# Small-head attention by pairs of groups: 32-row score matmuls and a mix in 32-column strips, in a twelve-stage decoder kernel

## The chip, the cores and the metric

The kernel runs on one core of one Trainium2 chip. The metric is the device time of one execution in microseconds (us). PE is TensorE, DVE is VectorE, ACT is ScalarE, POOL is GpSimd, SP is SyncE; PEld is TensorE's weight load.

## What is computed

Four decoder layers of three parts each: twelve stages, on an `x` of 8 sequences x 128 tokens x 256 features, all in float32. Three of the stages are attention with small heads:

```python
# stage 1 (L0_xattn, k and v from ctx) and stage 3 (L1_attn, causal)
q = (x @ Wq.T).reshape(b, s, G, GS, HD)      # G=8 groups, GS=4 heads each, HD=8
k = (src @ Wk.T).reshape(b, s, G, HD); v = (src @ Wv.T).reshape(b, s, G, HD)
scores = einsum("bqgjd,bkgd->bgjqk", q, k) / sqrt(HD)   # masked
ctx = einsum("bgjqk,bkgd->bqgjd", softmax(scores), v)
x = x + ctx.reshape(b, s, D) @ Wo.T
# stage 10 (L3_xattn): 8 heads of 16 tokens, attention between features
qk = einsum("bdm,bdn->bmn", qh, kh) * 0.25   # 256 x 256 for a head
x = x + einsum("bmn,bcn->bcm", softmax(qk), vh).reshape(b, c, m)
```

The other nine stages (attention with heads of 128, memory attention, feed-forward parts, a scan) are not touched.

## The kernel before

Each engine has its own instruction list and waits on counting semaphores; `x` stays in SBUF through all stages, and a stage begins when the one before has added its result. Every stage begins with a layer norm: DVE normalizes a sequence, PE turns it into `psum[3 + q]`, ACT copies it to `xnT`. Stages 1, 3 and 10 share `pe_small`, `dve_small`, `act_small` and `pool_small`, a loop over the sequences `b` whose body runs over eight groups `g` (four heads; in stage 10 one head, m in two halves). The first sequence stands ahead of the loop.

For a group in stages 1 and 3, POOL makes `KP` (line 923): the 128 rows of `KB` with all but the 8 rows of a head set to zero, four times over, so that one matmul of 128 rows gives the scores of four heads. PE writes the mask into the bank (L714, bf16) and adds `QB x KP` (L716, 512 columns). DVE takes the maxima (L825) and scales them (L828); ACT does the exponentials, 128 columns at a time, with their sums (L900). PE turns the four blocks (L724) into bank `TP`, DVE copies them (L820), and PE multiplies by the values (L741): the turned probabilities are the weights and 8 value columns stream. The PE order in a group is: `transposed` of three groups ago, `mix` of four groups ago, `scores`. Four score banks and two buffers of turned probabilities hold this. A sequence starts with the projections of q and k (L690) and v (L697), which DVE copies (L808, L816); its end (`invert_sums`, `divide`, turning L751, copy L851, output L759, addition L855) falls into the groups of the next sequence. Stage 10 has no projections and no mask: L709 gives the scores, from 128 rows of `ctxn` and a POOL product (L920), L737 the mix with 16 columns streaming. A float32 matmul is two records in the trace, a transposition one.

## Time and profile before

| | |
|---|---|
| median of 3 runs | 2336.3 us (2334.1 to 2337.26) |
| the profiled execution's own time | 2337.84 us, span 2336.0 us |
| stage 1, first projection to last addition | 338.1 to 526.4 us |
| stage 3 | 690.2 to 877.7 us |
| stage 10, first scores to last addition | 1964.0 to 2118.0 us |
| mean granted TensorE clock | 0.94 of 2.4 GHz |

The span is what the instructions cover; 1.8 us of the execution's time lie outside it. A row gives the start in us, the duration in us, engine, line and operation, and the output and input tiles. `x4` says how many records are merged in it. `128*128` is the part of PE's array that a matmul uses, rows by columns. Matmuls are pipelined, so what one costs is read from the start of it to the start of the next. What stands in brackets is idle time of the engine and what ended it.

### The profile page before, as it was taken

How to read it: one execution, taken by the hardware profiler on the slowest of the kernel's cores; microseconds unless marked ns; L12 is line 12 of the kernel's file. 1: busy time of each engine (PE TensorE's matmuls, PEld its weight loads, DVE VectorE, ACT ScalarE, POOL GpSimd, SP SyncE). 2: the span in 40 equal slices, each digit the busy share in tenths (PEclk: the TensorE clock that was granted, in tenths of full speed). 3: DMA queues.
4: the chain of work that ended last, by engine and by line, in shares of the span. 5: the costliest groups of instructions: out<-in, count | busy, mean ns of one | idle time of the engine just before them, and what ended most of it. 6: DMA issues, size and time to landing. Idle time of an engine off the chain costs nothing.

```text
span 2336.0 us, 37188 instructions
## 1 busy us (share of the span) xinstructions
PE 2111.3 (90%) x11885; PEld 1729.8 (74%) x11885; DVE 1165.1 (50%) x2430; ACT 806.3 (35%) x2857; POOL 567.9 (24%) x583
## 2 busy tenths in 40 slices
PE   7999979996989995998899989999879966998997
PEld 6999967774657773555888878989769945886674
DVE  4444556665236665554456534444331155676443
ACT  2222235554126553222455522222223313553221
POOL 0111133452013330110334311111012201221672
PEclk9999989996999996999999989999779986998999
DMA  9000010000020000102000030000045542000233
GB/s 291 1 0 0 1 42 0 0 0 1 0 92 1 0 0 14 41 27 110 35 0 0 0 144 1 0 0 1 21 155 181 181 170 67 0 0 19 88 103 113
DMA packets 38298, 111.02 MB, mean 48 GB/s; under 512 B 7214, under 2 KB 20726, under 8 KB 32118
## 3 DMA queue, kind: packets, MB, share of 16 engines
q1 hardware_dynamic: 31494, 91.55, 11.3%
q0 software_dynamic: 6720, 18.36, 2.4%
q8 instruction: 51, 0.84, 0.2%
q14 instruction: 33, 0.27, 0.0%
HBM read 97.57 MB, written 12.32 MB: 47 GB/s over the span
## 4 chain that ended last, share of the span: by engine, by line
PE 83%; DVE 7%; issue 5%; POOL 2%; ACT 1%; DMA 1%; DVEq 0%; POOLq 0%; ACTq 0%; SPq 0%
PE bank L414 11%; PE bank L471 7%; PE bank L423 5%; PE bank L1327 5%; PE bank L716 5%; PE bank L460 4%; PE bank L741 4%; PE bank L1480 4%; PE bank L1491 3%; PE bank L436 3%; PE bank L724 3%; PE bank L1827 2%; PE bank L709 2%; PE bank L1231 2%; PE bank L1306 2%
## 5 line engine op out<-in xcount | busy, mean ns | idle before, releaser
L900 ACT ACTIVATE work<-bank,work 128x128 f32<-128x128 f32 (+1 forms) x640 | 240.3, 387 | 223.0 <-DVE work L828 223.0
L368 POOL TENSOR_TENSOR work<-work,small 128x512 f32<-128x512 f32 x98 | 101.9, 1039 | 653.5 <-DVE small L362 653.5
L414 PE MATMUL bank<-work,arena_a 128*128 128x256 f32 x1024 | 236.5, 385 | 3.1 <-issue 2.4
L414 PEld LDWEIGHTS bank<-work,arena_a 128*128 128x128 f32 x1024 | 197.8, 194 | 31.4 <-issue 2.8
L356 ACT ACTIVATE work<-bank,small 128x128 f32<-128x128 f32 x392 | 138.4, 365 | 168.1 <-DVE small L349 168.1
L599 ACT ACTIVATE work<-bank 128x512 f32<-128x512 f32 x96 | 57.3, 597 | 399.2 <-PE bank L460 399.2
L825 DVE TENSOR_REDUCE work<-bank 128x4 f32<-128x512 f32 (+1 forms) x192 | 132.8, 691 | 122.7 <-PE bank L716 87.2
L923 POOL TENSOR_TENSOR work<-work,heads 128x512 f32<-128x512 f32 x128 | 132.3, 1039 | 212.4 <-PE bank L716 114.0
L724 PEld LDWEIGHTS bank<-ident,work 128*128 128x128 f32 x768 | 94.3, 142 | 75.8 <-issue 55.4
L820 DVE COPY work<-bank 128x512 f32<-128x512 f32 x192 | 130.1, 678 | 4.9 <-PE bank L724 4.9
L716 PE MATMUL bank<-work 128*128 128x512 f32 x256 | 130.6, 591 | 0.0
L900 ACT ACTIVATION_READ_ACCUMULATOR work<-bank,work 128x1 f32 x640 | 129.7, 203 | 0.0
L471 PE MATMUL bank<-arena_a,work 128*128 128x256 f32 x512 | 127.4, 393 | 1.4 <-ACT work L599 1.4
L741 PEld LDWEIGHTS bank<-work 128*128 128x128 f32 x1024 | 124.4, 192 | 0.2
L724 PE MATMUL bank<-ident,work 128*128 128x128 f32 x768 | 116.2, 274 | 7.4 <-DVE work L820 6.7
L741 PE MATMUL bank<-work 128*128 128x8 f32 x1024 | 122.7, 246 | 0.0
L460 PE MATMUL bank<-work 128*128 128x128 f32 x768 | 106.3, 282 | 17.9 <-issue 14.0
L423 PE MATMUL bank<-arena_a,work 128*128 128x256 f32 x512 | 121.1, 379 | 0.0
L460 PEld LDWEIGHTS bank<-work 128*128 128x128 f32 x768 | 100.1, 195 | 27.3 <-issue 24.1
L1327 PE MATMUL bank<-xnT,arena_a 128*128 128x512 f32 x256 | 115.0, 593 | 0.7 <-ACT xnT L308 0.7
L321 PE MATMUL bank<-ident,work 128*128 128x128 f32 x144 | 33.0, 421 | 86.3 <-DVE work L296 86.1
L346 DVE TENSOR_REDUCE small<-bank 128x4 f32<-128x512 f32 x98 | 67.6, 690 | 86.3 <-PE bank L436 78.8
(341 smaller groups left out, 4225.6 us busy)
## 6 DMA issues: line engine op xcount, KB each, us to landing
arena_a<-in_fc SPq DMA_DIRECT2D x23, 1028.0 KB, 4.8
arena_b<-in_fc SPq DMA_DIRECT2D x8, 1024.0 KB, 13.1
arena_a<-pairs SPq DMA_DIRECT2D x24, 256.0 KB, 5.1
arena_a<-in_w13e SPq DMA_DIRECT2D x4, 1408.0 KB
arena_a<-in_codes SPq DMA_DIRECT2D x8, 384.0 KB, 3.1
arena_a<-in_scales SPq DMA_DIRECT2D x8, 384.0 KB, 3.7
arena_b<-in_w2e SPq DMA_DIRECT2D x2, 1408.0 KB
arena_a<-in_wq SPq DMA_DIRECT2D x4, 512.0 KB, 9.5
```

Of the source, the lines that this page charges most:

```text
L356: last = act.activation(PR[:, r, cols], SC[r][:, cols], ACT.Exp, bias=smax[:, r, j:j + 1], scale=scale, accum_out=(sums[:, r, j:j + 1] if ...
L414: last = pe.matmul(PJ[n][:, j * nt:(j + 1) * nt], w[:, k, h * P:(h + 1) * P], v[:, k, :], start=(k == 0), stop=(k == DC - 1))
L423: last = pe.matmul(PJ[2][:, t * nv:(t + 1) * nv], src[:, k, t * P:(t + 1) * P], c.wv[:, k, g * nv:(g + 1) * nv], start=(k == 0), stop=(k = ...
L460: mm = pe.matmul(ZP[:, j * P:(j + 1) * P], vals, PT[:, j, :], start=True, stop=True)
L471: mm = pe.matmul(OP[:, t * DM:(t + 1) * DM], ZS[:, part:part + P], c.wo[:, c.nh * g + j, :], start=(j == 0), stop=(j == c.nh - 1))
L716: pe.matmul(SC4[g % 4][:, :], QB[:, g // 4, :], KP[:, g % 2, :], start=False, stop=True).then_inc(scores_ready.sem, 1)
L724: last = pe.transpose(TP[:, j * P:(j + 1) * P], PR4[:, g % 4, j * P:(j + 1) * P], ident[:, :])
L741: last = pe.matmul(ZP[:, h * 8:h * 8 + 8], PT2[g % 2][:, j, :], VB[:, g * 8:g * 8 + 8], start=True, stop=True)
L825: dve.tensor_reduce(nmax4[:, r, 0:nh], SC4[r][:, :].rearrange("p (j t) -> p j t", j=nh), AX, ALU.max, negate=True).then_inc(dve_own, V.up())
L900: last = act.activation(PR4[:, g % 4, cols], SC4[g % 4][:, cols], ACT.Exp, bias=smax4[:, g % 4, j:j + 1], scale=scale, accum_out=sums32[:, ...
L923: pool.tensor_tensor(KP[:, g % 2, :].rearrange("p (j t) -> p j t", j=4), KB[:, g // 4, :].unsqueeze(1).to_broadcast([P, 4, P]), heads8[:, ...
L1327: last = pe.matmul(bank[:, :], c.up[r](g, f, k), xnT[:, k, h * 512:(h + 1) * 512], start=(k == 0), stop=(k == DC - 1))
```

## The change

Stages 1 and 3 go to `pe_heads`, `dve_heads`, `act_heads`, `pool_heads`, stage 10 to `pe_chan` and its companions. All of it is unrolled over the sequences, and a unit `u` is now a pair of groups, four for a sequence.

- Scores: `KP` is made once for four groups (`heads4`, by head inside a strip of 32 rows), two POOL products for a sequence where there were eight. A group's scores take the 32 rows that hold it (`QB[rows]`, `KP[rows]`), two adjoining strips for a unit, into two banks. The scale is put into q. In stage 10 `parity` masks every other head and two units share a mask.
- DVE takes the maxima of a unit in one reduction of 1024 columns, with no scaling after it, and copies eight turned blocks in one copy of 1024.
- Mix: zero-padded values (`VX`, `CX`, 32 columns) are now the weights, the turned probabilities stream (128 columns, 256 in stage 10), and the result comes out turned, in strips of 32 PSUM partitions. Sixteen matmuls for half a sequence in stages 1 and 3, eight in stage 10.
- The inverted sums are spread over the features, turned by PE (`pe_sums_turned`), copied by ACT, and multiplied in `divide`. The turning of the result and its copy are gone, in stage 10 the turning moves to the sums.
- The bias of stage 1 is added by POOL, the layer norm of stages 1 and 3 uses banks 0 to 3, and PE doesn't wait for all of it before the first projection.
- The order on PE: scores of unit u+2, turning of unit u, then by place: 0: second mix of the last sequence and its sums; 1: `project_qk` of the next; 2: output of the last, first mix; 3: `project_v` of the next.

```diff
-        psum = [ctx.enter_context(nc.psum_tensor(f"bank{i}", [P, 512], F32)) for i in range(8)]
+        banks = ctx.enter_context(nc.psum_tensor("bank", [P, 4096], F32))
+        psum = [banks[:, 512 * i:512 * (i + 1)] for i in range(8)]
...
+        def norm_bank(s, q):
+            return psum[q if s in (1, 3) else 3 + q]
...
+        SCP = [banks[:, 1024 * r:1024 * (r + 1)] for r in range(2)]
+        TPP, PJQ, MX = banks[:, 2048:3072], psum[6], psum[7]
+        PRP = [work[:, 1024 * r:1024 * (r + 1)] for r in range(2)]
...
+        def pe_transposed(u, ring):
+            pe.wait_ge(exp_done.sem, exp_done.at(u + 1))
+            pe.wait_ge(probsT_done.sem, probsT_done.at(u))
+            for j in range(8):
+                last = pe.transpose(TPP[:, j * P:(j + 1) * P], ring(u, j), ident[:, :])
+            last.then_inc(probsT_ready.sem, 1)
+
+        def pe_sums_turned(b):
+            pe.wait_ge(recip_ready.sem, recip_ready.at(b + 1))
+            for m in range(2):
+                last = pe.transpose(PJQ[:, m * P:(m + 1) * P], RS[:, m * P:(m + 1) * P], ident[:, :])
...
+        def dve_maxima(u, n):
+            dve.wait_ge(scores_ready.sem, scores_ready.at(u + 1))
+            dve.tensor_reduce(nmaxp[u % 2][:, 0:n], SCP[u % 2].rearrange("p (j t) -> p j t", j=n), AX, ALU.max,
+                              negate=True).then_inc(max_ready.sem, 1)
+
+        def dve_copy_transposed(u, ring):
+            dve.wait_ge(probsT_ready.sem, probsT_ready.at(u + 1))
+            dve.tensor_copy(ring[u % 4], TPP).then_inc(probsT_done.sem, 1)
+
+        def act_sums_turned(b):
+            act.wait_ge(aux_ready.sem, aux_ready.at(b + 1))
+            act.activation(RT_, PJQ[:, 0:DM], ACT.Copy).then_inc(aux_done.sem, 1)
...
+            def scores(u):
+                b, half = u // 4, u // 2 % 2
+                pe.wait_ge(kpad_ready.sem, kpad_ready.at(u // 2 + 1))
+                pe.wait_ge(exp_done.sem, exp_done.at(u - 1))
+                if u < 2:
+                    pe.wait_ge(xnt_done.sem, xnt_done.at(B))
+                mask = causal16[:, :].unsqueeze(1) if c.causal else mask16[:, b:b + 1, :]
+                for i in range(2):
+                    pe.matmul(SCP[u % 2][:, 512 * i:512 * (i + 1)].rearrange("p (j t) -> p j t", j=4), ident16[:, :],
+                              mask.to_broadcast([P, 4, P]), start=True, stop=False)
+                for i in range(2):
+                    rows = slice(32 * (2 * (u % 2) + i), 32 * (2 * (u % 2) + i) + 32)
+                    last = pe.matmul(SCP[u % 2][:, 512 * i:512 * (i + 1)], QB[rows, half, :], KP[rows, half, :],
+                                     start=False, stop=True)
+                last.then_inc(scores_ready.sem, 1)
+
+            def mix(b, half):
+                pe.wait_ge(probsT_done.sem, probsT_done.at(4 * b + 2 * half + 2))
+                pe.wait_ge(proj_done.sem, proj_done.at(3 * b + 3))
+                if half == 0:
+                    pe.wait_ge(mix_done.sem, mix_done.at(b))
+                    pe.wait_ge(out_done.sem, out_done.at(b))
+                for j in range(4):
+                    for q in range(4):
+                        pt = PTH[(2 * half + q // 2) % 4]
+                        last = pe.matmul(MX[32 * q:32 * q + 32, half * P:(half + 1) * P], VX[b % 2][:, 4 * half + q, j, :],
+                                         pt[:, 512 * (q % 2) + j * P:512 * (q % 2) + (j + 1) * P],
+                                         start=(j == 0), stop=(j == 3), skip_group_check=True)
+                last.then_inc(mix_ready.sem, 1)
...
+            pe.wait_ge(loaded[c.w], 16 * c.nw)
+            project_qk(0)
+            project_v(0)
+            scores(0)
+            scores(1)
+            for u in range(NU):
+                b, p = divmod(u, 4)
+                if u + 2 < NU:
+                    scores(u + 2)
+                pe_transposed(u, lambda u, j: PRP[u % 2][:, j * P:(j + 1) * P])
+                if p == 0 and b:
+                    mix(b - 1, 1)
+                    pe_sums_turned(b - 1)
+                if p == 1 and b + 1 < B:
+                    project_qk(b + 1)
+                if p == 2:
+                    if b:
+                        output(b - 1)
+                    mix(b, 0)
+                if p == 3 and b + 1 < B:
+                    project_v(b + 1)
+            mix(B - 1, 1)
+            pe_sums_turned(B - 1)
+            output(B - 1)
...
+            def invert_sums(b):
+                dve.wait_ge(exp_done.sem, exp_done.at(4 * b + 4))
+                dve.wait_ge(aux_ready.sem, aux_ready.at(b))
+                dve.reciprocal(RS.rearrange("p (h d) -> p h d", h=32), sumsp[b % 2].unsqueeze(2).to_broadcast([P, 32, 8])
+                               ).then_inc(recip_ready.sem, 1)
+
+            def divide(b):
+                dve.wait_ge(mix_ready.sem, mix_ready.at(2 * b + 2))
+                dve.wait_ge(aux_done.sem, aux_done.at(b + 1))
+                dve.wait_ge(out_ready.sem, out_ready.at(b))
+                dve.tensor_tensor(ZT, MX[:, 0:DM].rearrange("p (c t) -> p c t", c=2),
+                                  RT_.rearrange("p (c t) -> p c t", c=2), ALU.mult).then_inc(mix_done.sem, 1)
...
+            dve_maxima(0, 8)
+            dve_maxima(1, 8)
+            for u in range(NU):
+                b, p = divmod(u, 4)
+                if u + 2 < NU:
+                    dve_maxima(u + 2, 8)
+                dve_copy_transposed(u, PTH)
+                if p == 1:
+                    if b + 1 < B:
+                        copy_qk(b + 1)
+                    if b:
+                        divide(b - 1)
+                if p == 2 and b:
+                    add_out(b - 1)
+                if p == 3:
+                    if b + 1 < B:
+                        copy_v(b + 1)
+                    invert_sums(b)
+            divide(B - 1)
+            add_out(B - 1)
+
...
+        def pool_heads(s, c):
+            for r in range(2):
+                pool.memset(VX[r], 0.0).then_inc(pool_own, G.up())
+            pool.wait_ge(pool_own, G.now())
+            pool.sem_inc(spread_ready, 1)
+            for b in range(B):
+                if b == 1 and c.bo is not None:
+                    pool.wait_ge(xn_ready.sem, xn_ready.at(B))
+                    pool.tensor_tensor(x[:, :, :], x[:, :, :], c.bo.unsqueeze(1).to_broadcast([P, B, DM]), ALU.add
+                                       ).then_inc(bias_in, 1)
+                for half in range(2):
+                    pool.wait_ge(proj_done.sem, proj_done.at(3 * b + 2))
+                    pool.tensor_tensor(KP[:, half, :].rearrange("p (j t) -> p j t", j=4),
+                                       KB[:, half, :].unsqueeze(1).to_broadcast([P, 4, P]),
+                                       heads4[:, :].unsqueeze(2).to_broadcast([P, 4, P]), ALU.mult).then_inc(kpad_ready.sem, 1)
...
+        def pe_chan(s):
+            def scores(u):
+                b, e = u // 4, u // 2 % 2
+                pe.wait_ge(kpad_ready.sem, kpad_ready.at(u // 2 + 1))
+                pe.wait_ge(exp_done.sem, exp_done.at(u - 1))
+                for m in range(2):
+                    for i in range(2):
+                        q = 2 * (u % 2) + i
+                        rows = slice(32 * q, 32 * q + 32)
+                        last = pe.matmul(SCP[u % 2][:, 512 * i + DM * m:512 * i + DM * (m + 1)],
+                                         KP[rows, e, m * P:(m + 1) * P], ctxn[rows, b, :], start=True, stop=True)
+                last.then_inc(scores_ready.sem, 1)
+
+            def mix(b, e):
+                pe.wait_ge(probsT_done.sem, probsT_done.at(4 * b + 2 * e + 2))
+                pe.wait_ge(slice_ready.sem, slice_ready.at(b + 1))
+                if e == 0:
                     pe.wait_ge(mix_done.sem, mix_done.at(b))
-                    if c is not None:
-                        pe.wait_ge(proj_done.sem, proj_done.at(b * 3 + 3))
+                for k in range(DC):
+                    for q in range(4):
+                        pt = PTC[2 * e + q // 2]
+                        last = pe.matmul(MX[32 * q:32 * q + 32, 0:DM], CX[b % 2][:, e, k, 32 * q:32 * q + 32],
+                                         pt[:, 512 * (q % 2) + DM * k:512 * (q % 2) + DM * (k + 1)],
+                                         start=(e == 0 and k == 0), stop=(e == 1 and k == DC - 1), skip_group_check=True)
+                if e == 1:
+                    last.then_inc(mix_ready.sem, 1)
+
+            def block(u, j):
...
-                if s != 10:
+                if s not in (1, 3, 10):
```

## Rows read from the trace of the kernel before

**Rows 1.** The page: busy us of each engine (share of the span) and its instructions.
```profile
PE 2111.3 (90%) x11885; PEld 1729.8 (74%) x11885; DVE 1165.1 (50%) x2430; ACT 806.3 (35%) x2857; POOL 567.9 (24%) x583
```

**Rows 2.** Timeline, stage 1, one steady group (start us, us, engine line op, tiles).
```profile
410.32 0.60 PE L724 MATMUL bank<-ident,work 128*128 128x128 f32 x4
410.76 0.96 PE L741 MATMUL bank<-work 128*128 128x8 f32 x8
411.57 0.38 PE L714 MATMUL bank<-mask,ident 128*128 x1
411.79 1.02 PE L716 MATMUL bank<-work 128*128 128x512 f32 x2
...
412.64 0.49 PE L724 MATMUL bank<-ident,work 128*128 128x128 f32 x3
```

**Rows 3.** Timeline, stage 1: one sequence, from its projections to the output.
```profile
380.01 1.95 PE L690 MATMUL bank<-work,arena_b 128*128 128x128 f32 x16
...
402.73 1.95 PE L690 MATMUL bank<-work,arena_b 128*128 128x128 f32 x16
...
404.52 0.56 PE L697 MATMUL bank<-arena_b,work 128*128 128x64 f32 x4
...
404.72 0.76 DVE L808 TENSOR_TENSOR work<-bank,small 128x256 f32<-128x256 f32 x2 [0.89 <-PE bank L690]
...
405.64 2.04 POOL L923 TENSOR_TENSOR work<-work,heads 128x512 f32<-128x512 f32 x2 [6.27 <-DVE work L808]
...
406.92 0.39 PE L714 MATMUL bank<-mask,ident 128*128 x1 [0.61 <-POOL work L923]
...
418.79 1.11 PE L759 MATMUL bank<-arena_b,work 128*128 128x256 f32 x4
...
419.74 0.38 PE L714 MATMUL bank<-mask,ident 128*128 x1
```

**Rows 4.** Timeline, stage 10: two groups on PE, and two sequences' additions on DVE.
```profile
1985.20 0.60 PE L724 MATMUL bank<-ident,work 128*128 128x128 f32 x4
...
1986.45 1.11 PE L709 MATMUL bank<-ctxn,work 128*128 x4
1987.40 0.60 PE L724 MATMUL bank<-ident,work 128*128 128x128 f32 x4
...
1993.60 0.41 DVE L855 TENSOR_TENSOR x<-x,bank 128x256 f32 x1
2012.24 0.41 DVE L855 TENSOR_TENSOR x<-x,bank 128x256 f32 x1
```

**Rows 5.** Groups of instructions in stage 1, 338 to 529 us (busy us, mean ns | idle before).
```profile
L900 ACT ACTIVATE work<-bank,work 128x128 f32<-128x128 f32 x256 | 90.4, 367 | 74.4 <-DVE work L828 74.4
L820 DVE COPY work<-bank 128x512 f32<-128x512 f32 x64 | 43.1, 674 | 1.6 <-PE bank L724 1.6
L851 DVE COPY work<-bank 128x256 f32<-128x256 f32 x8 | 3.3, 410 | 0.8 <-PE bank L751 0.8
```

**Rows 6.** Timeline, PE, stage 9: matmuls of 64 rows between matmuls of 128.
```profile
1938.06 1.22 PE L2225 MATMUL bank<-arena_a,work 64*128 64x256 f32 x2 [11.54 <-DVE work L2185]
1939.20 1.22 PE L2227 MATMUL bank<-ident,arena_b 128*128 128x128 f32 x4
```

**Rows 7.** Windows: us, then busy time of PE, PEld, DVE, ACT, POOL, then PEclk (granted clock), DMA share, GB/s.
```profile
333.75:338.00 4.25, 3.68 (x16) 3.03 (x16) 3.98 (x8) 2.89 (x8) 0.82 (x2) 0.51 0.89 348
529.90:537.05 7.15, 7.14 (x8) 2.07 (x8) 2.06 (x3) 2.09 (x2) 0.00 (x0) 0.50 0.00 0
1938.06:1956.50 18.44, 18.44 (x48) 11.39 (x48) 2.95 (x7) 0.00 (x0) 0.00 (x0) 0.50 0.27 98
518.85:522.25 3.40, 3.21 (x27) 2.98 (x26) 1.70 (x4) 1.57 (x3) 3.40 (x5) 1.00 0.00 0
522.30:526.00 3.70, 2.76 (x6) 1.47 (x6) 0.76 (x3) 0.00 (x0) 3.70 (x5) 0.50 0.00 0
```

**Rows 8.** Timeline, PE, stage 2: eight matmuls of 64 rows.
```profile
529.90 7.14 PE L1205 MATMUL bank<-arena_b 64*96 64x512 f32 x8 [0.32 <-DVE arena_b L1143]
```

More of the change, by code:

```diff
@@ L754, in output @@
-            def output(b):
-                if c is None:
-                    return
-                pe.wait_ge(aux_done.sem, aux_done.at(b + 1))
-                for k in range(2):
-                    last = pe.matmul(SH[:, 0:DM], ZT[:, k, :], c.wo[:, k, :], start=(k == 0), stop=(k == 1))
-                last.then_inc(out_ready.sem, 1)
-            def earlier(b, g, n):
-                return (b, g - n) if g >= n else (b - 1, g + 8 - n)
-            def body(b, first=False):
-                project(b, first)
-                for g in range(8):
-                    if not first or g >= 3:
-                        transposed(*earlier(b, g, 3))
-                    if not first or g >= 4:
-                        mix(*earlier(b, g, 4))
-                    if not first and g == 4:
-                        result_transposed(b - 1)
-                    if not first and g == 5:
-                        output(b - 1)
-                    scores(b, g, first)
@@ L892, in act_small @@
-        def act_small(s, c):
-            nh = 2 if c is None else 4
-            scale, w = 0.25 if c is None else c.scale, 512 // nh
-            with A.loop(B, 0) as b:
-                for g in range(8):
-                    act.wait_ge(max_ready.sem, max_ready.at(b * 8 + g + 1))
-                    for j in range(nh):
-                        cols = slice(j * w, (j + 1) * w)
-                        last = act.activation(PR4[:, g % 4, cols], SC4[g % 4][:, cols], ACT.Exp,
-                                              bias=smax4[:, g % 4, j:j + 1], scale=scale,
-                                              accum_out=sums32[:, g * nh + j:g * nh + j + 1])
-                    last.then_inc(exp_done.sem, 1)
@@ new lines, in output @@
+            def output(b):
+                pe.wait_ge(mix_done.sem, mix_done.at(b + 1))
+                for k in range(2):
+                    last = pe.matmul(MX[:, DM:2 * DM], ZT[:, k, :], c.wo[:, k, :], start=(k == 0), stop=(k == 1))
+                last.then_inc(out_ready.sem, 1)
+            pe.wait_ge(loaded[c.w], 16 * c.nw)
[19 more added lines that the diff above has]
+                    project_v(b + 1)
@@ new lines, in act_heads, with exps @@
+        def act_heads(s, c):
+            def exps(u):
+                b, p = divmod(u, 4)
+                act.wait_ge(max_ready.sem, max_ready.at(u + 1))
+                act.wait_ge(probsT_ready.sem, probsT_ready.at(u - 1))
+                for j in range(8):
+                    last = act.activation(PRP[u % 2][:, j * P:(j + 1) * P], SCP[u % 2][:, j * P:(j + 1) * P], ACT.Exp,
+                                          bias=nmaxp[u % 2][:, j:j + 1], scale=1.0,
+                                          accum_out=sumsp[b % 2][:, 8 * p + j:8 * p + j + 1])
+                last.then_inc(exp_done.sem, 1)
+            for u in range(NU):
+                exps(u)
+                if u % 4 == 1 and u > 4:
+                    act_sums_turned(u // 4 - 1)
+            act_sums_turned(B - 1)
@@ new lines, in pe_chan @@
+        def pe_chan(s):
[14 more added lines that the diff above has]
+                if e == 0:
+                    pe.wait_ge(mix_done.sem, mix_done.at(b))
+                for k in range(DC):
[7 more added lines that the diff above has]
+            def block(u, j):
+                i, k, m = j // 4, j // 2 % 2, j % 2
+                at = 512 * i + DM * m + P * k
+                return PRP[u % 2][:, at:at + P]
+            scores(0)
+            scores(1)
+            for u in range(NU):
+                b, p = divmod(u, 4)
+                if u + 2 < NU:
+                    scores(u + 2)
+                pe_transposed(u, block)
+                if p == 0 and b:
+                    mix(b - 1, 1)
+                    pe.wait_ge(aux_done.sem, aux_done.at(b - 1))
+                    pe_sums_turned(b - 1)
+                if p == 2:
+                    mix(b, 0)
+            mix(B - 1, 1)
+            pe.wait_ge(aux_done.sem, aux_done.at(B - 1))
+            pe_sums_turned(B - 1)
@@ new lines, in act_chan, with exps @@
+        def act_chan(s):
+            def exps(u):
+                b, p = divmod(u, 4)
+                act.wait_ge(max_ready.sem, max_ready.at(u + 1))
+                act.wait_ge(probsT_ready.sem, probsT_ready.at(u - 1))
+                for j in range(4):
+                    last = act.activation(PRP[u % 2][:, j * DM:(j + 1) * DM], SCP[u % 2][:, j * DM:(j + 1) * DM], ACT.Exp,
+                                          bias=nmaxp[u % 2][:, j:j + 1], scale=1.0,
+                                          accum_out=sumsp[b % 2][:, 4 * p + j:4 * p + j + 1])
+                last.then_inc(exp_done.sem, 1)
+            for u in range(NU):
+                exps(u)
+                if u % 4 == 1 and u > 4:
+                    act.wait_ge(out_done.sem, out_done.at(u // 4 - 1))
+                    act_sums_turned(u // 4 - 1)
+            act.wait_ge(out_done.sem, out_done.at(B - 1))
+            act_sums_turned(B - 1)
```

341 lines of the change are left out of this document (121 added, 220 removed).

## The prediction

> **What bounds the kernel now.** I read the page first: PE is busy for nine tenths of the span, the next engine for half of it [rows 1]. The three stages take 188, 188 and 154 us, 530 of 2336. I then read the timeline of a steady stretch of each. In stage 1 one group takes PE 2.32 us, back to back: turning 0.44, mix 0.81, mask 0.22, scores 0.85 [rows 2]. The mix is the odd one: eight records with only 8 columns streaming take 0.10 us each, so loading the turned probabilities sets its price. From one sequence to the next it is 22.72 us (380.01 to 402.73) [rows 3]: eight groups (18.56), projections of q and k 1.79, the value projection about 0.4, output 0.95, turning and waits 1.0. Stage 3 has the same program with another mask. In stage 10 a group is 2.20 us and a sequence 18.64 [rows 4]. PE sets the end in all three; what shortens its list shortens the kernel, one for one. Last I read what the granted clock did where PE used a part of its rows, since the change makes half of its work of that kind [rows 7, 8].
>
> **DVE, ACT, POOL.** Nothing there becomes the bound. A PSUM copy is 0.41 us at 256 columns and 0.67 at 512 [rows 5], so about 1.2 at 1024; four maxima, four copies and some 3.3 us of small ones make 13 us for a sequence. ACT keeps its 32 exponentials at 0.35 [rows 5], 11 us, and its copy of the sums. POOL makes two products at 1.02 instead of eight. All of this hides under PE's 18 us or more. The scaling of the maxima, the moved bias and the earlier first projection lie off the path or are worth under 1 us for a stage, by my estimate from the code's order. No DMA is added or moved past a queue; two small constants of another shape take the place of two. Unrolling adds nothing to PE's list of matmul records: 146 for a sequence before and after, by the code.
>
> **PE in stages 1 and 3, for a sequence at the full clock.**
> - Kept: masks 8 x 0.22 = 1.76; turning 32 x 0.11 = 3.52; projections 2.2; output 0.95; two turnings of sums 0.22. Sum 8.65.
> - Scores. A float32 matmul is two records, 0.43 each for 512 columns [rows 2], and both records of a matmul lie in the same strip, so they can't overlap each other. The trace has no two strips at work at once. Bounds: nothing overlaps, 1.71 for a pair; all does, 0.86. I take the middle: records start in order, so the first record of the second strip runs beside the second record of the first: 3 x 0.43 = 1.28, 5.12 for four units (bounds 3.4 and 6.8).
> - Mix. Now 32 matmuls of 128 streaming columns, 64 records at 0.112 (16 records in 1.79 [rows 3]). Alone 7.2; all four strips at once 1.8; in pairs as above 2 x 17 x 0.112 = 3.8. It was 8 x 0.81 = 6.5.
> - Change of array shape. In stage 9 two records of 64 rows alternate with four of 128; each part takes 1.14 us at half clock [rows 6], where its streams are 0.86 (the 64-row stream of stage 2 is eight records of 512 columns in 7.14 [rows 8]). 0.29 us stays for each change. At the full clock I take 0.2 (bounds 0.15 and 0.29). A sequence has twelve changes: into and out of the scores of each unit and of each mix. 2.4 us.
> - A new wait. `project_qk` stands at the end of place 1, and the next instruction on PE is the scores of the next sequence, which need `KP`, which needs POOL, which needs both copies of DVE. Before, the same chain ran from 404.52 to 406.92, 2.40 us, and all but 0.61 of it lay under the value projection, a turning and a mix [rows 3]. These now stand elsewhere. I charge 2.4; behind it wait turning, output and mix, and through them DVE and ACT.
> - A second one. `mix(b, 0)` waits for `out_done`, the addition of an output issued just before it. DVE must first finish its maxima of 1024 and its copy of 1024. From the end of the scores: maxima to 1.4, copy to 2.6, addition to 3.1, where PE is free at 2.2. 0.9 us.
>
> Sum: 8.65 + 5.12 + 3.8 + 2.4 + 2.4 + 0.9 = 23.3, against 22.72. The mix gains 2.7 and the scores 1.7, and shape changes and waits give it back.
>
> The Trainium skill (TensorEngine Tiling (Array Packing), section Tiling Modes, Key Properties) says that a change of tiling mode drains the engine; the 0.29 us agrees. Without such drains the sum for a sequence would be 20.9, 38 us less over stages 1 and 3.
>
> **Stage 10.** Scores: 16 matmuls of 256 columns, in pairs 4 x 5 x 0.213 = 4.3; turning 3.5; mix 2 x 9 x 0.213 = 3.8; sums 0.2; changes 2.4; small waits for DVE's longer copies 0.4. 14.7 against 18.64: 3.9 less, 8 sequences, -32 us.
>
> **The clock.** After four microseconds of full-row turning PE enters stage 1 at 2.4 GHz. A stream of 64-row records lasted 7.15 us with PE busy all the time and stayed at 1.2 GHz; so did the mixture of 64 and 128 rows over 18.44 us. At the end of stage 1 PE was busy for 3.21 of 3.40 us, mostly with thin mixes, and behind that it ran at 1.2 GHz [rows 7]. Partly filled or thin work stands beside the lower level each time. In the new list a wait of 2.4 us is followed by 32-row scores. I expect the clock to fall there in three sequences of four, and to return in the block of turning, output and mix. While it is low, mask 0.44, scores 1.28, turning 0.88 and output 0.95 take twice their time, 3.5 more, less what the second wait then saves: 3.3, on average 2.5 for a sequence. The same happens once at the start of each stage, where the first scores wait for the first exponentials (3 each; in stage 10, which begins at 1.2 GHz, 5).
>
> **Sum.** Stages 1 and 3: 23.3 + 2.5 = 25.8, 3.1 more than 22.72, 16 sequences: +49. Stage 10: -32. Starts: +11. Together +28 on 2337.84: 2366, and since that execution lies 1.5 us over the median of the runs, 2364.
>
> **The rivals.**
> - B, the clock stays low. If 32-column strips count as little as 32-row ones, nothing in stage 10 is dense enough to raise it, and in stages 1 and 3 it falls as soon as it rises. Every stream doubles: 2 x 17.6 + 12 x 0.3 + 3.0 = 41.8 for a sequence, +305; stage 10 27.6, +72. 2713. For it: the 18.44 us of stage 9, where half of the stream time was in full rows. Against it: the mix streams through all 128 rows, and only its columns are few. It decides from the point where the mix doesn't lift the clock.
> - C, the strips don't overlap in float32. Scores +1.7, mix +3.4: 30.9 a sequence, +131; stage 10 20.2, +13; starts +11. 2491. For it: nothing in the trace overlaps. Against: the parts share neither rows nor output.
> - D, faster: overlap as forecast, and the clock holds at 2.4 GHz. 23.3 a sequence, +9; stage 10 -32. 2313. For it: in the loop of before the clock stood at 2.4 GHz over a third of the time in thin mixes. It decides if less than 1 us for a sequence is run at 1.2 GHz.
> - E, faster: four strips at once. Scores 3.4 and mix 1.8: 19.6 a sequence, 21.9 with clock falls, -13; stage 10 at DVE's 12.5, -49; starts +11: 2285. If the clock held too, 2237. Against it: the two records of a matmul share a strip. The Trainium skill (TensorE: Matmul & The Clock Gate, Part 3) gives 3.07 times for four row strips of 512 columns; no run here shows it, and it would put the time near this one.
>
> **How the numbers follow.** A 0.33, B 0.17, C 0.14, D 0.20, E 0.16. The predicted time is that of A, 2364, its own range 2335 to 2395. The range for all, 2260 to 2500, takes in C, D and most of E and leaves out B. A difference under 0.2%, 4.7 us, is about what a measurement of this kernel can't tell from none. Faster: D, E and a sixth of A, 0.41; same 0.04; slower 0.55.
>
> **What would show it.** The period of a sequence from one `project_qk` to the next: 25 to 26 us, in stage 10 14.7. Record starts inside a score pair: 0.43 apart for three records is A, together is E, four in a row C. A gap of 2.4 us on PE ahead of the first mask of a sequence, ended by POOL; one of 0.9 ahead of the first mix, ended by DVE. 0.2 us between scores and turning. The granted clock of the stages between 0.7 and 0.95; 0.5 throughout would be B, 1.00 D. I would be wrong if PE's instruction list, unrolled, had to wait for its fetch, or if the copies of 1024 columns cost much over 1.2 us, because then DVE bounds the light units.

## The result, and the profile after

The changed kernel takes 2253.0 us, median of four runs (2251.4 to 2254.2), where the kernel before took 2336.4 beside it: a ratio of 0.9644, 95% interval 0.9627 to 0.9661. The forecast was 2364, with 2260 as its lower end. It was wrong in sign and the time lies outside the range. The profiled execution spans 2249.6 us, 86.4 less than before.

The page of the changed kernel, busy us of each engine:

```profile
PE 1972.2 (88%) x11619; PEld 1541.9 (69%) x11629; DVE 1126.7 (50%) x2109; ACT 775.9 (34%) x2860; POOL 445.6 (20%) x454
```

Windows of the changed kernel, stages 1, 3 and 10, each from its first projection (stage 10: first scores) to its last addition. The columns are those of [rows 7]:

```profile
335.42:510.80 175.38, 146.16 (x1169) 89.01 (x1168) 109.11 (x151) 98.37 (x526) 35.11 (x33) 0.88 0.00 1
671.59:842.20 170.61, 141.35 (x1169) 87.64 (x1168) 107.85 (x143) 98.27 (x525) 16.29 (x16) 0.91 0.04 15
1921.57:2033.70 112.13, 93.91 (x784) 61.94 (x784) 98.69 (x125) 64.90 (x265) 15.24 (x47) 0.91 0.01 1
```

The same windows of the kernel before:

```profile
338.07:526.40 188.33, 179.73 (x1168) 139.94 (x1168) 124.68 (x256) 107.80 (x522) 84.88 (x94) 0.99 0.00 0
690.20:877.74 187.54, 179.72 (x1168) 139.92 (x1168) 123.92 (x255) 107.78 (x522) 68.56 (x71) 0.99 0.03 10
1966.00:2118.10 152.10, 145.34 (x1037) 132.14 (x1035) 103.77 (x224) 75.73 (x265) 37.95 (x62) 0.98 0.00 0
```

PE's count of records in stages 1 and 3 is the same, as forecast (146 a sequence), yet it is busy for 146 and 141 us instead of 180. Stage 10 began at 1963.96 before, so it took 154.1. The three stages together lose 13.0 + 16.9 + 42.0 = 71.9 us. The other 14.6 lie outside them (2.7 ahead of stage 1, 3.0 between 1 and 3, 6.8 between 3 and 10, 2.1 behind 10), where the change touches no more than the layer norms, the start of the first projections and stage 10's first masked products. The sums agree with the 86.4 within rounding.

Timeline of PE in the changed kernel, one sequence of stage 1; it answers to [rows 3]:

```profile
455.17 1.06 PE L719 MATMUL bank<-xnT,arena_b 128*128 128x128 f32 x8
456.07 1.06 PE L719 MATMUL bank<-ctxT,arena_b 128*128 128x128 f32 x8
459.27 0.61 PE L739 MATMUL bank<-mask,ident 128*128 128x512 bf16 x2 [2.15 <-POOL work L892]
459.81 1.75 PE L743 MATMUL bank<-work 32*128 32x512 f32 x4
461.50 1.97 PE L689 MATMUL bank<-ident,work 128*128 128x128 f32 x8
463.26 1.20 PE L764 MATMUL bank<-arena_b,work 128*128 128x256 f32 x4
465.20 1.08 PE L756 MATMUL bank<-arena_a,work 128*32 128x128 f32 x32 [0.74 <-DVE x L834]
...
469.13 0.59 PE L739 MATMUL bank<-mask,ident 128*128 128x512 bf16 x2
469.66 1.13 PE L743 MATMUL bank<-work 32*128 32x512 f32 x4
470.71 1.10 PE L689 MATMUL bank<-ident,work 128*128 128x128 f32 x8
471.74 1.08 PE L756 MATMUL bank<-arena_a,work 128*32 128x128 f32 x32
472.75 0.44 PE L695 MATMUL bank<-ident,work 128*128 128x128 f32 x2
...
475.71 1.06 PE L719 MATMUL bank<-xnT,arena_b 128*128 128x128 f32 x8
```

Read it from start to start. A score pair, four records of 512 columns that cost 0.43 each alone, takes 1.05 us (469.66 to 470.71). A mix, 32 records at 0.109, takes 1.01 (471.74 to 472.75) where one strip after another would take 3.5. Both waits of the forecast are there: 2.15 us ended by POOL, 0.74 ended by DVE. The sequence takes 20.5 us, and over the seven steps of stage 1 the mean is 20.04 (335.4 to 475.7), of stage 3 19.38.

Record starts, the four of the pair at 469.66 and the first eight of the mix at 471.74, from the trace:

```
469.656 469.663 | 470.189 470.196
471.740 471.747 471.753 471.760 | 471.873 471.880 471.887 471.893
```

Two strips start 7 ns apart, and the second pass of each begins when the first passes are done. That is rival E's sign, "together".

In stage 10 DVE's last addition of a sequence ends every 12.35 us (at 1951.8, 1964.1, 1976.5, and so on, six steps), and PE waits for DVE's copy at each turning:

```profile
1984.15 1.13 PE L905 MATMUL bank<-ctxn,work 32*128 32x256 f32 x8
1985.69 1.07 PE L689 MATMUL bank<-ident,work 128*128 128x128 f32 x8 [0.40 <-DVE arena_b L705]
```

The granted clock, windows of the changed kernel:

```profile
457.05:460.18 3.13, 0.98 (x5) 0.41 (x6) 1.27 (x4) 1.68 (x10) 2.00 (x2) 1.00 0.00 0
460.18:463.60 3.42, 3.42 (x13) 2.10 (x10) 1.32 (x2) 0.04 (x1) 0.04 (x1) 0.50 0.00 0
463.60:480.66 17.06, 14.03 (x136) 8.80 (x136) 12.31 (x18) 11.80 (x65) 1.94 (x2) 1.00 0.00 1
480.66:487.49 6.83, 6.22 (x40) 3.92 (x40) 3.30 (x4) 2.90 (x16) 6.83 (x9) 0.50 0.00 1
```

It falls behind the wait for POOL, in which PE worked 0.98 of 3.13 us, and is back 3.4 us later. The forecast had this too, but as a fall in three sequences of four that costs 3.3 us, 2.5 for a sequence on average. Stage 1 ran 42.3 us at 1.2 GHz, stage 3 30.6.

### The profile page after: what moved, and what is told of

Read it like the earlier page. It is cut to its first block, busy times and chain, and to the rows that moved or that the text cites. A ratio compares the mean times of both kernels' runs of the same rounds, so it can differ in the third digit from the quotient of the medians.

```text
span 2249.6 us, 34312 instructions
## 1 busy us (share of the span) xinstructions
PE 1972.2 (88%) x11619; PEld 1541.9 (69%) x11629; DVE 1126.7 (50%) x2109; ACT 775.9 (34%) x2860; POOL 445.6 (20%) x454
## 4 chain that ended last, share of the span: by engine, by line
PE 49%; DVE 7%; issue 4%; ACT 1%; POOL 1%; DMA 0%; DVEq 0%; POOLq 0%; ACTq 0%; SPq 0%
PE bank L419 8%; PE bank L476 5%; PE bank L1403 5%; PE bank L1556 4%; PE bank L1567 4%; PE bank L428 3%; PE bank L465 3%; PE bank L1903 2%; PE bank L1382 2%; PE bank L441 2%; PE bank L1920 2%; PE bank L1835 1%; PE bank L380 1%; PE bank L689 1%; DVE arena_b L705 1%
## 5 line engine op out<-in xcount | busy, mean ns | idle before, releaser
L869 ACT ACTIVATE work<-bank,work 128x128 f32<-128x128 f32 x512 | 179.5, 389 | 117.2 <-DVE work L700 67.4
L361 ACT ACTIVATE work<-bank,small 128x128 f32<-128x128 f32 x392 | 138.5, 365 | 164.1 <-DVE small L354 164.1
L700 DVE TENSOR_REDUCE work<-bank 128x8 f32<-128x1024 f32 (+1 forms) x96 | 115.8, 1208 | 98.5 <-PE bank L743 90.7
L465 PE MATMUL bank<-work 128*128 128x128 f32 x768 | 105.7, 281 | 17.8 <-issue 14.0
L465 PEld LDWEIGHTS bank<-work 128*128 128x128 f32 x768 | 99.6, 194 | 27.1 <-issue 23.9
L869 ACT ACTIVATION_READ_ACCUMULATOR work<-bank,work 128x1 f32 x512 | 117.1, 229 | 0.0
L351 DVE TENSOR_REDUCE small<-bank 128x4 f32<-128x512 f32 x98 | 67.6, 690 | 86.4 <-PE bank L441 78.5
L476 PEld LDWEIGHTS bank<-arena_a,work 128*128 128x128 f32 x512 | 93.3, 192 | 13.5 <-ACT work L604 1.9
L441 PE MATMUL bank<-work 128*128 128x128 f32 x768 | 101.4, 275 | 0.0
L441 PEld LDWEIGHTS bank<-work 128*128 128x128 f32 x768 | 98.8, 192 | 2.7
L428 PEld LDWEIGHTS bank<-arena_a,work 128*128 128x128 f32 x512 | 92.4, 190 | 10.0
L1593 ACT ACTIVATE work<-bank,arena_a 128x128 f32<-128x128 f32 x184 | 52.4, 368 | 122.7 <-PE bank L1556 122.7
## 6 DMA issues: line engine op xcount, KB each, us to landing
arena_b<-in_fc SPq DMA_DIRECT2D x8, 1024.0 KB, 13.3
```

The source lines that it names most:

```text
L361: last = act.activation(PR[:, r, cols], SC[r][:, cols], ACT.Exp, bias=smax[:, r, j:j + 1], scale=scale, accum_out=(sums[:, r, j:j + 1] if ...
L428: last = pe.matmul(PJ[2][:, t * nv:(t + 1) * nv], src[:, k, t * P:(t + 1) * P], c.wv[:, k, g * nv:(g + 1) * nv], start=(k == 0), stop=(k = ...
L441: last = pe.matmul(SC[g % 2][:, j * P:(j + 1) * P], q[:, j, :], kk[:, 0 if c.gqa else j, :], start=not c.causal, stop=True, skip_group_che ...
L465: mm = pe.matmul(ZP[:, j * P:(j + 1) * P], vals, PT[:, j, :], start=True, stop=True)
L476: mm = pe.matmul(OP[:, t * DM:(t + 1) * DM], ZS[:, part:part + P], c.wo[:, c.nh * g + j, :], start=(j == 0), stop=(j == c.nh - 1))
L700: dve.tensor_reduce(nmaxp[u % 2][:, 0:n], SCP[u % 2].rearrange("p (j t) -> p j t", j=n), AX, ALU.max, negate=True).then_inc(max_ready.sem, 1)
```

## Experiments

Ratios are to the kernel before, run beside each on one chip. The times of stages 1, 3 and 10 come from each run's trace, cut as above. The changed kernel has 175.4, 170.6 and 112.1.

**1. Both score matmuls in one strip.**

```diff
-rows = slice(32 * (2 * (u % 2) + i), 32 * (2 * (u % 2) + i) + 32)
+rows = slice(64 * (u % 2), 64 * (u % 2) + 32)   # stage 10 likewise
```

> Both score matmuls of a pair read the same 32-row strip (the first one's) instead of two neighbouring ones, in stages 1, 3 and 10, so half of the score groups are left out of the result and computed twice from the wrong strip; everything else is as in the changed kernel. Theory T: two strips overlap wholly, both passes of each, so a pair costs 0.86 us of streams at the full clock and, in one strip, 1.72. Stages 1 and 3: 16 sequences x 4 pairs x 0.86 = +55; stage 10: 32 pairs x 0.86 = 27, of which PE's waits for DVE (about 0.36 a unit, 11 in all) take some: +16. About 2253 + 71 = 2324. Rival, my forecast's price: a pair costs 1.28 in strips, so one strip adds 0.43 a pair: +28 and at most +14, 2280 to 2295. Rival, no overlap is worth anything (the record starts are an artefact): 2253.

2361.4 us, ratio 1.0101 (1.0028 to 1.0175): 108 us above the changed kernel, far above both rivals and 37 above the theory. Stages: 212.7, 205.5, 151.6. Timeline of a unit at the full clock:

```profile
759.36 0.60 PE L739 MATMUL bank<-causal,ident 128*128 128x512 bf16 x2
759.88 1.98 PE L743 MATMUL bank<-work 32*128 32x512 f32 x4
761.79 1.09 PE L689 MATMUL bank<-ident,work 128*128 128x128 f32 x8
```

The pair takes 1.91 us instead of 1.05. Its records start one after another, 0.43 to 0.53 apart: sign C. 0.86 x 4 x 8 = 27.5 of the 37.3 and 34.9 us in stages 1 and 3 is the lost overlap, so the theory's price per pair was right. The rest is the clock: 65.9 and 51.9 us at 1.2 GHz instead of 42.3 and 30.6. Stage 10 rose by 39.5, more than twice what was expected. Its period was 14.14 (+1.8, PE-bound now), and it ran 73 us at 1.2 GHz instead of 20. Part of this may belong to the execution and not to the edit: the first period was 23.6 us (see number 9).

**2. Scores over all 128 rows.**

```diff
-rows = slice(32 * (2 * (u % 2) + i), 32 * (2 * (u % 2) + i) + 32)
+rows = slice(0, P)                              # stage 10 likewise
```

> The score matmuls read all 128 rows instead of a 32-row strip in stages 1, 3 and 10, so they sum over four groups and the result is another; number and length of the streams are those of the same-strip kernel. No change of array shape is left around the scores, 8 fewer for a sequence. Against the same-strip kernel, theory T, 0.1 us a change: 24 x 0.8 = -19, less in stage 10 if DVE sets its pace; and with full rows the granted clock should fall less often in stages 1 and 3, worth up to 20 more: 2324 - 19 - 15 = 2290. Rival, the forecast's 0.2 us a change: 24 x 1.6 = -38, and with the clock 2270. Rival, a change costs nothing and the clock doesn't mind strips: equal to the same-strip kernel.

2273.9 us, ratio 0.974 (0.9705 to 0.9774). Stages: 182.4, 177.5, 115.7. That is 87 us under experiment 1, where the theory had 34; the price of a change lies between the theory's 0.1 and the forecast's 0.2, and the rest is the clock.

```profile
755.26 0.59 PE L739 MATMUL bank<-causal,ident 128*128 128x512 bf16 x2
755.69 1.88 PE L743 MATMUL bank<-work 128*128 128x512 f32 x4
757.40 1.04 PE L689 MATMUL bank<-ident,work 128*128 128x128 f32 x8
758.37 1.08 PE L756 MATMUL bank<-arena_a 128*32 128x128 f32 x32
```

Beside experiment 1 this prices a change of array shape at the full clock. Masks 0.43 (0.52 before a strip), pair 1.72 (1.91), turning 0.97 (1.02): 0.33 us less for a unit's two changes, 0.17 each. The mix has 0.10 going in (a turning ahead of it takes 0.97, ahead of an output 0.87) and 1.01 - 8 x 0.109 = 0.14 coming out. A sequence pays 4 x 0.33 + 2 x 0.24 = 1.8, where the forecast had 2.4. At 1.2 GHz the stages spent 15, 7 and 6.5 us, against 42, 31 and 20 with strips, and 66, 52 and 73 in experiment 1, whose streams are the same in number and length. Whether the few rows or the changes of shape hold the clock down isn't told apart by this. So the row strips save 4 x (1.72 - 1.05 - 0.14) = 2.1 us a sequence and lose about 1 of it again to the clock. For the whole kernel they are worth some 20 us.

**3. The mix strip by strip.**

```diff
-for j in range(4):
-    for q in range(4):
+for q in range(4):
+    for j in range(4):                          # stage 10 likewise
```

> Same matmuls, other order: the mix goes strip by strip (four matmuls in one column strip, then the next strip) instead of round the four strips. Theory T1, strips overlap only where matmuls that follow each other in the list lie in different strips: 29 records of 32 stand one behind another, 3.2 us for a mix instead of 1.0, +2.2 x 2 x 16 = +70, and in stage 10 +1.9 x 2 x 8 = 30 less some 11 of PE's waits: about 2253 + 89 = 2342. Theory T2, each strip has a queue of its own that runs ahead of the list: no change, 2253. Between (a queue of one or two): 2280 to 2320.

2299.0 us, ratio 0.9833 (0.9798 to 0.9868). Stages: 195.4, 196.4, 122.6. A mix of stage 3:

```profile
753.36 2.46 PE L756 MATMUL bank<-arena_a,work 128*32 128x128 f32 x32
755.75 0.44 PE L695 MATMUL bank<-ident,work 128*128 128x128 f32 x2
```

2.39 us, between T1's 3.2 and T2's 1.0. The starts show why:

```
753.359 753.493 753.601 753.711 753.819 753.826 753.929 753.959 754.038 754.069 ...
```

The first strip goes alone for four records of its eight, then the second strip's first record starts 7 ns behind its fifth, and from there two strips run side by side. The first record of a strip can be told in the trace: it lasts 0.297 us, the others 0.273. The four longer ones start at 753.36, 753.83, 754.29 and 754.76, each with the fifth record of the strip before. PE's list runs some four records ahead of a busy strip, and no further. This is where my model of overlap broke, as told below. In stage 10 the steady period is still 12.35; the 10 us more there come from its start (first period 17.6), which number 9 shows without any edit.

**4. The projection ahead of a turning.**

```diff
+if p == 1 and b + 1 < B:
+    project_qk(b + 1)
 pe_transposed(u, ...)
-if p == 1 and b + 1 < B:
-    project_qk(b + 1)
```

(and on DVE `copy_qk` ahead of `dve_copy_transposed`)

> The projection of the next sequence's q and k stands ahead of the turning of place 1 instead of behind it, and DVE copies q and k ahead of its copy of that turned block. Theory: the wait of 2.15 us for POOL ahead of a sequence's first mask now has a turning (1.0 us) inside, so it falls to about 1.1, 14 sequences x 1.05 = -15; a gap half as long also lets the clock fall less often: up to another -8. 2230 to 2240. Rival: the wait comes back as one for ACT's copy of the turned sums ahead of the projection, or for DVE's later copy of the turned block ahead of the mix: 2250 to 2256.

2221.5 us, ratio 0.9523 (0.9476 to 0.957). Stages: 159.9, 155.9, 112.0. The period in steady state is 18.0 to 18.2, and the wait is shorter by most of a turning, 1.28 us instead of 2.15 in stage 1 and 1.09 instead of 1.97 in stage 3:

```profile
749.72 1.04 PE L689 MATMUL bank<-ident,work 128*128 128x128 f32 x8
751.85 0.61 PE L739 MATMUL bank<-causal,ident 128*128 128x512 bf16 x2 [1.09 <-POOL work L892]
```

The kernel gains 31 us, more than the 23 of the expectation and twice what the wait alone gives. With the shorter wait the clock stayed up nearly throughout, 19.1 and 9.1 us at 1.2 GHz in stages 1 and 3 instead of 42.3 and 30.6.

**5. The first mix one place later.**

```diff
 if b: output(b - 1)
-mix(b, 0)
-if p == 3 and b + 1 < B:
-    project_v(b + 1)
+if p == 3:
+    mix(b, 0)
+    if b + 1 < B: project_v(b + 1)
```

> The first mix of a sequence stands behind the turning of place 3 instead of behind the output of place 2, so a mask, a score pair and a turning lie between the output and the mix that waits for its addition. Theory: the wait of about 0.85 us for DVE's addition goes and nothing takes its place: 14 x 0.85 = -12, and up to -6 by fewer falls of the clock: 2253 to 2235-2241. Rival: PE then waits elsewhere for the same DVE, whose list is as long as before: 2250 to 2256.

2237.4 us, ratio 0.9582 (0.9546 to 0.9618). Stages: 164.1, 159.6, 112.1. The wait for `out_done` is gone from both, and 11 us each with it in the profiled execution, the fastest of the four; the median lies 16 under the changed kernel, as expected. The wait was on the path, and it was worth more than the 0.60 to 0.99 us that it lasted: stages 1 and 3 also ran 11 us less each at 1.2 GHz.

**6. The sums inverted once, then spread.**

```diff
-dve.reciprocal(RS[...], sumsp[b % 2]...to_broadcast([P, 32, 8]))
+dve.reciprocal(RI, sumsp[b % 2])
+dve.tensor_copy(RS[...], RI...to_broadcast([P, 32, 8]))   # stage 10 likewise, 16 sums
```

> DVE inverts the 32 (stage 10: 16) sums once and spreads the results by a copy, instead of inverting 256 elements read by broadcast, which took 1.74 us in stages 1 and 3 and 4 x 0.51 in stage 10. Theory: stage 10 is bound by DVE (period 12.35 us, PE waits for its copy at every turning), so 1.4 us off DVE's list come off the period: 8 x 1.4 = -11. In stages 1 and 3 the reciprocal lies beside PE's work: 0 to -3 (the last sequence of each). 2239 to 2243. Rival: stage 10 is bound by PE's list or by shared waits, and nothing moves: 2253.

2249.6 us, ratio 0.962 (0.9584 to 0.9657), which doesn't stand apart from the changed kernel's 0.9644. Stages: 174.2, 172.8, 109.2. Groups and rows of DVE, first the changed kernel, then this one:

```profile
L820 DVE RECIPROCAL work<-work 128x256 f32<-128x256 f32 x7 | 12.2, 1740 | 0.0
L953 DVE RECIPROCAL work<-work 128x64 f32<-128x64 f32 x29 | 13.0, 508 | 0.0
```

```profile
473.70 0.34 DVE L822 RECIPROCAL inverse_sums<-work 128x32 f32<-128x32 f32 x1
474.07 0.29 DVE L824 COPY work<-inverse_sums 128x256 f32<-128x256 f32 x1
...
1988.01 1.22 DVE L702 TENSOR_REDUCE work<-bank 128x4 f32<-128x1024 f32 x1 [0.73 <-PE bank L909]
```

The theory missed. The period of stage 10 fell from 12.35 to 12.02, not to 10.9. DVE's list became 1.0 us shorter and not 1.4 (the four reciprocals took 1.70 from start to start, the new reciprocal and its copies 0.69). And DVE now idles 0.73 us at the maxima, waiting for scores. Those stand on PE behind a turning, a mix and a turning of sums, all back to back, and that turning had waited for DVE's copy:

```profile
1984.47 1.06 PE L691 MATMUL bank<-ident,work 128*128 128x128 f32 x8 [0.34 <-DVE arena_b L707]
...
1986.83 1.13 PE L909 MATMUL bank<-ctxn,work 32*128 32x256 f32 x8
```

So a chain through both engines stood right behind DVE's list: copy, turning, mix, turning of sums, scores, maxima. In the profile's chain of this stretch ACT doesn't appear.

**7. All three together.** Experiments 4, 5 and 6 in one kernel.

> Early projection, late mix and small reciprocal together. If they are independent: -31 (measured for the early projection) -12 -11 = 2199, from 2193 to 2205; stages 1 and 3 then run at some 17.0 us a sequence with the clock at 2.4 GHz nearly throughout. Rival: the early projection has already taken what the late mix would give, since with a full clock DVE's list (13 us) is closer behind: 2208 to 2212.

2212.3 us, ratio 0.9485 (0.9443 to 0.9526). Stages: 152.0, 147.0, 109.2, 50 us less than the changed kernel, of which the stretch from stage 3 to stage 10, the same program, took 6 back (1085.4 us instead of 1079.4). The median is the rival's number (2208 to 2212) and not the 2199 of three independent gains, but its reason isn't borne out. On top of experiment 4 the late mix still took a full 0.97 us off a steady period (18.15 to 17.18, 17.97 to 17.00), and the profiled stages 1, 3 and 10 together gave 19.6 of the 23 expected. What is missing lies in the stretch from stage 3 to stage 10, 8.2 us longer here than in the profile of experiment 4.

**8. A turning into the rest of the wait.** `pe_transposed(u)` ahead of `scores(u + 2)` at place 2, and DVE's copy ahead of its maxima.

> The three together, and at place 2 the turning stands ahead of the next sequence's first mask and scores, whose KP is late, instead of behind them; its exponentials are long done then. Theory: the last 1.1 us of the wait for POOL is filled by a turning of 1.0 us: 14 x 1.0 = -14 against the three together, about 2185. Rival: the scores, their maxima and exponentials come 1 us later by it, and a turning at place 0 of the next sequence waits for ACT instead: no gain, 2199.

2214.8 us, ratio 0.9492 (0.9445 to 0.9539). No gain, but not for the rival's reason:

```profile
708.39 1.04 PE L691 MATMUL bank<-ident,work 128*128 128x128 f32 x8
710.84 1.07 PE L691 MATMUL bank<-ident,work 128*128 128x128 f32 x8 [1.41 <-DVE arena_a L707]
711.74 0.60 PE L741 MATMUL bank<-causal,ident 128*128 128x512 bf16 x2
```

A turning writes `TPP`, which exists once, so the second of two neighbours waits for DVE's copy of the first (1.41 us). The wait only changed its name.

**9. The changed kernel and number 7 once more,** with the next two on one chip.

> The changed kernel as it is, run beside the next three on one chip so that they can be compared with it: 0.9644 of the kernel before, about 2253 us on a chip where that one takes 2336.

> Early projection, late mix and small reciprocal together, as before (2212 us, 0.9485). Expected the same, 2205 to 2216: the profiled stages 1, 3 and 10 gave 50 us against the changed kernel, of which the stretch between stages 3 and 10 took 6 back, where the program is the same and only the phase of the clock differs.

2256.5 us, ratio 0.9671 (0.9646 to 0.9696), and 2214.4 us, ratio 0.9478 (0.9458 to 0.9498). The second one's profile has the same stages 1 and 3, but stage 10 took 121.3: its first period was 17.6, and 51 us of it were at 1.2 GHz. The program is that of number 7, with 109.2, so a stage 10 that starts slowly and costs 12 us more is a thing of the single execution. The profiles of experiments 1 and 3 have a slow start too, so only the steady period of their stage 10 can be put down to their edits.

**10. Number 7 without the masks.**

```diff
-for i in range(2):
-    pe.matmul(SCP[...], ident16, mask..., start=True, stop=False)
```

> The three together, with the mask matmuls of stages 1 and 3 left out (the scores are then unmasked). It asks how far behind PE the next bound stands. PE's list loses 4 x 0.53 = 2.1 us of 17.0 for a sequence. Theory: PE's list sets the pace, 16 x 2.1 = -34 against the three together: 2178. Rival: DVE (12.2 us of work a sequence) and the chain maxima, exponentials, turning, copy (1.2 + 2.8 + 1.0 + 1.2) take over as they do in stage 10, where 1.4 us less work gave 0.33: -5 to -15, 2197 to 2207.

2188.2 us, ratio 0.936 (0.9336 to 0.9384), 26 less than number 7, between the theory's 34 and the rival's 5 to 15. Stages: 147.9, 134.6, 109.2. Stage 3 gave 12.4 of 17, stage 1 only 4.1 to 4.5, though DVE and ACT had time left in both (102 and 98 us busy of 148 in stage 1, 99 and 98 of 135 in stage 3). Two windows of it, stage 1 and stage 3:

```profile
337.00:484.90 147.90, 129.63 (x1105) 85.97 (x1104) 101.82 (x159) 98.36 (x525) 35.13 (x33) 0.87 0.01 1
648.80:783.40 134.60, 117.55 (x1106) 78.93 (x1104) 98.81 (x152) 98.42 (x526) 16.30 (x16) 0.95 0.04 18
```

Stage 1 had a mean clock of 0.94 in number 7, and taking the masks out brought it to 0.87. PE's wait for POOL is the same in both kernels, 1.28 us in a steady sequence of stage 1 and 1.09 in stage 3. In stage 1 the clock stayed up behind six such waits in number 7, and here it fell behind each of the six. Behind the waits of 1.09 it stayed up in both. Whether that is for want of full-row work or of work at all isn't told apart.

**11. The second mix into the rest of the wait.** On top of number 7:

```diff
 if p == 0 and b:
-    mix(b - 1, 1)
     pe_sums_turned(b - 1)
+if p == 1 and b:
+    mix(b - 1, 1)
```

> The three together, and the second mix of the sequence before stands behind the turning of place 1 instead of behind that of place 0, into the rest of the wait for POOL's KP. Filling it with a turning failed because a turning needs DVE's copy of the turning before (the two banks are single); a mix needs only copies that are long made. Theory: 1.0 of the 1.09 us is filled, 14 x 1.0 = -14 to the three together: about 2198. Rival: divide on DVE and with it output and the chain behind come 1 us later and PE waits there: 2212.

2198.2 us, ratio 0.9431 (0.9392 to 0.9469). Stages: 142.6, 140.5, 109.2.

```profile
708.20 1.04 PE L691 MATMUL bank<-ident,work 128*128 128x128 f32 x8
709.16 1.08 PE L758 MATMUL bank<-arena_a 128*32 128x128 f32 x32
710.33 0.61 PE L741 MATMUL bank<-causal,ident 128*128 128x512 bf16 x2
```

As expected. Hardly a wait for POOL is left (0.27 us in stage 1; in stage 3 the mix takes 1.17 to the next mask instead of 1.01), and the steady period is 16.02 us in stage 1 and 15.84 in stage 3. This is the best version of those that leave nothing out, 58 us under the changed kernel on the same chip and 137 under the kernel before.

## Why the prediction was wrong

**The step that failed** is the overlap of strips: "both records of a matmul lie in the same strip, so they can't overlap each other", and "I take the middle: records start in order". The first half is true (a strip's second pass waits for its first), but I made a queue of PE's list. Experiment 3's record starts show that it runs about four records ahead of a busy strip, so while strip one works on its first pass, strip two has already begun. A pair of scores then overlaps wholly, and so do the four strips of the mix, even more so as neighbours in its list lie in different strips. Experiment 1 shows that the overlap is real: without it a pair costs 0.86 us more. I had the lower bounds, 3.4 and 1.8, and took the middle between them and the upper ones, for no row spoke. The Trainium skill did speak (TensorE: Matmul & The Clock Gate, Part 3: concurrent row strips, 3.07 times for four). I gave rival E 0.16. In these runs two row strips gave 1.91 / 1.05 = 1.8 times with their changes, and four column strips 3.5 / 1.01 = 3.5; four row strips weren't run.

The terms of a sequence in stages 1 and 3, forecast and measured, at the full clock:

| term | forecast | measured | from |
|---|---|---|---|
| kept work | 8.65 | 8.7 | 15.84 of experiment 11, less 0.16 of wait and the next three |
| scores | 5.12 | 3.44 | pair without changes, 0.86 |
| mix | 3.8 | 1.74 | 8 x 0.109, twice |
| shape changes | 2.4 | 1.8 | experiments 1 and 2 |
| wait for `KP` | 2.4 | 2.15 and 1.97 | timeline |
| wait for `out_done` | 0.9 | 0.60 to 0.99 | timeline |
| sum | 23.3 | 18.8 and 18.6 | with 0.99; least periods 18.80 and 18.61 |
| clock falls | 2.5 | 1.2 and 0.8 | mean periods 20.04 and 19.38 |

**The account.** The forecast was +28, the spans differ by -86.4. The 114 between them, within rounding:
- Stages 1 and 3: 25.8 became 19.7, 16 sequences, -97. Of the 6.1 us a sequence, 4.3 are scores, mix and shape changes, 1.5 the clock.
- Stage 10: 14.7 (its terms add up to 14.6) became 12.35, -19. Here DVE's list sets the period and not PE's. "Nothing there becomes the bound" was wrong for this stage; under E the forecast had named DVE as the limit, at 12.5.
- Starts and ends of the stages: forecast +11. Each stage's length less eight periods is 15.1, 15.5 and 13.3 us, where it was 6.6, 5.8 and 5.0 (periods 22.72 and 18.64 of [rows 3, 4]): +26.5. Two units of 1024 columns deep, PE waits for the first exponentials and again at the end for copies and sums. Rows of stages 3 and 10 of the changed kernel, and of the end of stage 1:

```profile
505.20 1.08 PE L756 MATMUL bank<-arena_a,work 128*32 128x128 f32 x32 [1.32 <-DVE arena_a L705]
...
682.08 1.01 PE L739 MATMUL bank<-causal,ident 128*128 128x512 bf16 x2 [2.76 <-ACT work L869]
...
1927.02 2.08 PE L905 MATMUL bank<-ctxn,work 32*128 32x256 f32 x8 [3.23 <-ACT work L984]
```

- Elsewhere: -14.6, forecast nothing. The longest piece, from stage 3 to stage 10, took 1086.2 us before, 1079.4 in the changed kernel, and between 1077 and 1085 in the thirteen profiles of kernels with the new stages, whose program there is the same. It goes with the clock: of these stretches 174.9 us were at 1.2 GHz before, 154.4 in the changed kernel, 145.4 in the shortest (experiment 4), 167.6 and 171.3 in the two longest (7 and 8). So these 6.8 us are most likely the clock's, and luck, and no merit of the change; that is read from the profiles and not tested. Why it falls there more often in one profile than in another was not tried and stays open.

**What was right.** The bound (PE in stages 1 and 3), the mechanism and place of both waits, PE's unchanged count, the clock falling behind the wait and coming back. Experiments 4 and 5 show that each wait cost what it lasted and some clock besides, and experiment 2 that the clock is lower with 32-row scores and their changes of shape, as the forecast had it.

**The rivals.** A fell with the overlap. B and C fell. D had the wrong overlap and a clock that doesn't fall, which it does. E is what happened: its period was 19.6, 21.9 with the clock (measured 18.7 and 19.7), its stage 10 12.5 (12.35). Its time, 2285, was 32 too high, mostly through the shape changes and the clock, and its 2237 was for a clock that holds.

**What had no price in the forecast.** `invert_sums` takes 1.74 us, which I had put among some small operations; in stage 10, where DVE sets the pace, 4 x 0.51. Experiment 6 shows that this cost next to nothing here, because a chain through PE stands right behind.

## What to carry to other kernels

When a change puts work into parts of an array that run at once, and no row shows them at once, the bounds lie far apart and the middle is no safer than an end. Say which mechanism would give each, and ask of a queue not only "in order?" but "how far ahead does it run?". Put neighbours of the list into different strips.

A wait on PE is priced with the clock that it costs: taking 0.87 us out of it gave 1.7 us of period here (20.04 and 19.38 became 18.30 and 17.65). And before filling a wait with other work, look for the buffer which that work needs: a turning brought the wait back, a mix didn't. And compare two kernels stage by stage over more than one execution: the same program differed by 12 us in stage 10, and by 8 in a stretch that no edit touched.

## What the runs showed of the hardware

- Two row strips and four column strips in float32 overlap wholly, both passes; records start 7 ns apart. A busy strip lets about four further records be taken behind it (experiment 3, from record starts and durations alone).
- A change between full rows or columns and strips costs 0.17 us (rows) and 0.12 (columns) at 2.4 GHz, against 0.29 at 1.2 GHz for 64 rows, by the forecast's estimate from [rows 6].
- A reciprocal on DVE took 1.74 us for 256 elements, 0.51 for 64, 0.34 for 32; a copy of 256 from SBUF 0.29.
- Leaving 0.53 us of full-row masks out of each unit lowered the mean clock of stage 1 from 0.94 to 0.87, with PE's wait of 1.28 us unchanged.
